# Deep pair-product kernel: the first chunk's field rows made on TensorE by 0/1 selection in place of loads

**Profiler page.** One profiled execution on the slowest core, in us unless ns is written; L12 is line 12 of the kernel. 1 busy time (PEld: TensorE's weight loads), 2 busy tenths in 40 slices (PEclk: granted clock), 3 DMA queues, 4 the chain that ended last, 5 costly groups with the idle time before them and its releaser, 6 DMA issues.

```text
span 554.4 us, 6315 instructions
## 1 busy us (share of the span) xinstructions
PE 546.4 (99%) x2041; PEld 383.6 (69%) x2041; DVE 529.1 (95%) x483; ACT 388.0 (70%) x431; POOL 519.2 (94%) x231
## 2 busy tenths in 40 slices
PE   8899999999999999999999999999999999999997
PEld 3346577777777777777777777777777777777765
DVE  5679999999999999999999999999999999999986
ACT  1456586867868687786867768687786867778664
POOL 0578899999999999999999999999999999999996
PEclk9999999999999999999999999999999999999999
DMA  8999391845828276491846738285491936737000
GB/s 339 379 390 400 148 340 51 345 161 195 322 85 313 122 286 241 151 365 25 328 166 220 298 115 312 101 306 211 159 360 40 334 144 233 294 103 267 10 2 9
DMA packets 23272, 120.17 MB, mean 217 GB/s; under 512 B 3392, under 2 KB 4364, under 8 KB 13000
## 3 DMA queue, kind: packets, MB, share of 16 engines
q1 hardware_dynamic: 22952, 119.51, 58.5%
q10 hardware_dynamic: 288, 0.26, 0.1%
HBM read 118.46 MB, written 1.31 MB: 216 GB/s over the span
## 4 chain that ended last, share of the span: by engine, by line
PE 84%; DMA 5%; DVE 4%; POOL 3%; issue 2%; ACT 1%; SPq 1%; DVEq 0%; ACTq 0%; POOLq 0%
PE z L723 84%; DMA w_exact<-w 2%; DMA rest_lo<-lo 2%; POOL lo L590 2%; DVE raw L505 1%; DVE d_raw L505 1%; DMA rest_tile<-rest_hi 1%; DVE lo L520 1%; DVE exact L505 1%; POOL lo L635 0%; ACT hi L768 0%; ACT maps L787 0%; POOL w_lo L604 0%; SPq L369 0%; DVE sums L536 0%
## 5 line engine op out<-in xcount | busy, mean ns | idle before, releaser
L590 POOL TENSOR_TENSOR lo<-raw,hi 128x1024 fp32r<-128x1024 f32 x212 | 501.9, 2426 | 8.6 <-ACT hi L768 7.7
L768 ACT ACTIVATE hi<-raw 128x1024 fp32r<-128x1024 f32 x212 | 223.4, 1061 | 120.0 <-DVE raw L505 108.0
L505 DVE TENSOR_TENSOR raw<-spread,maps 128x1024 f32<-128x1024 f32 x198 | 235.7, 1214 | 2.9 <-DMA spread<-x_spread 1.9
L723 PE MATMUL z<-hi,w_hi 128*128 128x512 f32 x576 | 229.0, 398 | 0.6 <-ACT hi L768 0.5
L723 PE MATMUL z<-hi,w_lo 128*128 128x512 f32 x544 | 214.5, 394 | 0.0
L723 PE MATMUL z<-lo,w_hi 128*128 128x512 f32 x576 | 195.6, 429 | 0.7 <-POOL lo L590 0.7
L723 PE MATMUL z<-exact,w_exact 128*128 128x512 f32 (+1 forms) x322 | 150.5, 594 | 1.6 <-DVE exact L505 1.3
L723 PEld LDWEIGHTS z<-lo,w_hi 128*128 128x128 f32 x576 | 108.0, 188 | 46.6 <-issue 21.5
L723 PEld LDWEIGHTS z<-hi,w_hi 128*128 128x128 f32 x576 | 108.1, 188 | 32.0 <-issue 3.6
L723 PEld LDWEIGHTS z<-hi,w_lo 128*128 128x128 f32 x544 | 102.0, 188 | 25.0 <-issue 0.5
L723 PEld LDWEIGHTS z<-exact,w_exact 128*128 128x128 f32 (+1 forms) x322 | 60.3, 189 | 54.5 <-issue 42.7
(11 more groups left out here) (27 smaller groups left out, 78.9 us busy)
## 6 DMA issues: line engine op xcount, KB each, us to landing
spread<-x_spread SPq DMA_DIRECT2D x80, 1024.0 KB, 6.3
fields<-x_fields SPq DMA_DIRECT2D x31, 512.0 KB, 6.2
fields<-x_fields SPq DMA_DIRECT2D x15, 768.0 KB, 4.5
w_exact<-w SPq DMA_DIRECT2D x10, 256.0 KB, 12.0
spread<-x_fields SPq DMA_DIRECT2D x1, 768.0 KB, 8.8
rest_tile<-rest_hi SPq DMA_DIRECT2D x30, 24.0 KB
raw<-w SPq DMA_DIRECT2D x1, 512.0 KB, 5.9
spread<-x_fields SPq DMA_DIRECT2D x1, 512.0 KB, 9.7
```

Source lines behind the costliest of these rows:

```text
L505: nc.vector.tensor_tensor(products, by_field, by[0:rows, :].unsqueeze(1).to_broadcast([rows, tiles, COLS]), ALU.mult).then_inc(ready, 1)
L590: nc.gpsimd.tensor_tensor(low_part(layer, c, k), raw[:, PLACE[S][layer, c, k] % RAW_RING, :, :], hi[:, place % HI_RING, :, :].bitcast(fp32 ...
L723: mm = nc.tensor.matmul(z_of(layer, c)[:, :], w[0:rows, :], part[0:rows, :], start=(step == FIRST_STEP[layer, c] and p == 0), stop=(step = ...
L768: nc.scalar.activation(hi[:, count % HI_RING, :, :], products, ACT.Copy).then_inc(hi_ready, 1)
```

**Starting point.**

| what | value |
|---|---|
| time, median of 3 runs | 556.65 us (556.65 to 556.74) |
| profiled execution: its time, and the span of its records | 556.52 us, 554.4 us |
| TensorE busy | 546.4 us (99%) |
| VectorE busy | 529.1 us (95%) |
| GpSimd busy | 519.2 us (94%) |
| ScalarE busy | 388.0 us (70%) |
| four warm-up matmuls on TensorE, at the start | 1.45 us to 7.88 us |
| DMA from 20 to 25 us of the span | mean busy share of the 16 engines 1.01, 408 GB/s |
| VectorE's waits for spread inputs in the first 80 us | 5.2 us before exact couples (4 waits), 1.9 us before others (3 waits) |
| TensorE, VectorE, GpSimd busy from 200 to 300 us | 100.00, 99.65, 99.89 us |

**Reference program.**

```python
x0 = inputs                      # [512, 39, 16]
xk = inputs
for idx, (W, b) in enumerate(params):        # W: [39, fields of xk, 128]
    z = jnp.einsum('bhd,bkd,hks->bsd', x0, xk, W) + b[None, :, None]
    z = jax.nn.relu(z)
    if idx != n_layers - 1:
        xk = z[:, :64, :]
        direct.append(z[:, 64:, :])
    else:
        direct.append(z)
logit = jnp.sum(jnp.concatenate(direct, axis=1), axis=-1)
```

**Change tried.** Of the first chunk only the left tile of layer 0 is still loaded, and of the second chunk's first five tiles likewise only the left one. The right tiles of three couples of the first chunk and of two couples of the second are made on TensorE: a matmul of a 0/1 matrix with the 39 rows of inputs copies the wanted row into each of 128 PSUM rows. For this x_both (103 rows, the 39 rows of both chunks twice, at rows 0 and 64) and picks (the 0/1 matrices of six tiles, 103 rows) are loaded. The first couple is selected in fp32 from the raw rows. For the others ScalarE rounds all 103 rows to fp32r, and VectorE (first chunk) or GpSimd (second) replaces rows 64 to 102 by the remainder, so that one fp32r matmul sums both parts. The products of VectorE then read the selected tiles from PSUM, in banks that other buffers use later. The first couple is multiplied tile by tile. GpSimd now adds the second part of layer 0's weights, which VectorE did. SyncE's quarters of layer 1 no longer wait for the early tiles' place.

```diff
+PICKED = TILES0 - 1
+PICK_ROWS = 64 + FIELDS
+PICKS = PICKED // 2 + EARLY
+
...
-    yield 0, 0, range(COUPLES[0])
+    for k in range(COUPLES[0]):
+        yield 0, 0, range(k, k + 1)
     yield 0, 1, range(EARLY)
...
-        early = spread[:, 3:5, :, :].rearrange("p q t c -> p (q t) c")[:, 0:1 + 2 * EARLY, :]
+        picking = spread[0:PICK_ROWS, SPREAD_RING - 1, :, :].rearrange("p t c -> p (t c)")
+        picks_raw = picking[:, 0:PICKED * 128].rearrange("p (t r) -> p t r", r=128)
+        x_raw = picking[:, PICKED * 128:PICKED * 128 + 2 * COLS].rearrange("p (a c) -> p a c", c=COLS)
...
+        picks_rounded = lo[0:PICK_ROWS, 0, :, :].rearrange("p t c -> p (t c)")[:, 0:PICKED * 128].rearrange(
+            "p (t r) -> p t r", r=128)
+        x_split = lo[0:PICK_ROWS, 1, :, :]
+        early_left = raw[:, 1, 1, :]
         direct = sb("direct", [128, 2, COLS])
...
-        z = [pb(f"z{n}", [128, COLS]) for n in range(3)]
-        maps1 = pb("maps1", [128, COLS])
-        maps2 = pb("maps2", [128, COLS])
-        copies = pb("copies", [128, COLS])
+        z0_bank = pb("z0", [128, COLS])
+        z2_bank = pb("z2", [128, COLS])
+        z1_copies = pb("z1_copies", [128, 2, COLS])
+        maps = pb("maps", [128, 2, COLS])
         d_raw = pb("d_raw", [128, 2, COLS])
+        z = [z0_bank, z1_copies[:, 0, :], z2_bank]
+        copies = z1_copies[:, 1, :]
+        maps1, maps2 = maps[:, 0, :], maps[:, 1, :]
+        picked_pairs = [pair[:, :, :] for pair in (d_raw, maps, z1_copies, d_raw, z1_copies)]
 
         w0_loaded = [sem(f"w0_loaded{p}") for p in range(W0_PARTS)]
         w0_rest_loaded = sem("w0_rest_loaded")
@@ -278,13 +295,21 @@
...
-                if c == 1:
+                if c <= 1:
 
                     if p == 1:
                         return
                     e = 1 if p == 0 else e
                 sp.dma_start(fields[:, a:e, :], x_fields[c, :, a:e, :]).then_inc(fields_loaded[p], 16)
 
-            def load_early(p):
-                a, e = FIELD_CUTS[p:p + 2]
-                sp.dma_start(early[:, a:e, :], x_fields[1, :, a:e, :]).then_inc(early_loaded[p], 16)
+            def load_x(c):
+                sp.dma_start(x_raw[:, c, :], x_both[:, c, :]).then_inc(x_loaded[c], 16)
 
             def store_rest():
 
...
-                elif slot in (3, 4):
-                    wait_multiplied(sp, 0, 1, EARLY - 1)
+                elif slot == SPREAD_RING - 1:
+                    sp.wait_ge(picked, PICKS)
                 sp.dma_start(spread[:, slot, :, :], x_spread[c, :, 4 * q:4 * q + 4, :]).then_inc(
...
+            load_x(0)
             load_fields(0, 0)
+            sp.dma_start(picks_raw[:, 2:, :], picks[:, 2:, :]).then_inc(picks_loaded[1], 16)
             sp.dma_start(w0_staged[:, W0_CUTS[1]:, :, :], w0[:, W0_CUTS[1]:, :, :]).then_inc(w0_loaded[1], 16)
-            load_fields(0, 1)
-            load_fields(0, 2)
+            load_x(1)
+            sp.dma_start(early_left, x_fields[1, :, 0, :]).then_inc(early_left_loaded, 16)
             sp.dma_start(w_exact[0][0:ROWS_REST, TILES0 - 1, :], w0_rest).then_inc(w0_rest_loaded, 16)
-            load_early(0)
-            load_early(1)
             for q in range(QUADS):
                 load_weights(1, q)
                 load_spread(0, q)
                 if q == REST_QUAD:
                     sp.dma_start(rest_fields, x_rest).then_inc(rest_fields_loaded, 16)
+            wait_multiplied(sp, 0, 0, COUPLES[0] - 1)
             load_fields(1, 0)
             load_fields(1, 2)
...
-                        if ahead:
-                            dve.wait_ge(early_loaded[k], 16)
+                        if c == 0 or ahead:
+                            if ahead:
+                                dve.wait_ge(early_left_loaded, 16)
+                            elif k == 0:
+                                dve.wait_ge(fields_loaded[0], 16)
+                            if not rest and (c, k) != (0, 0):
+                                dve.wait_ge(picked, (k if c == 0 else COUPLES[0] - 1 + k) + 1)
                         elif k < 3:
-                            dve.wait_ge(fields_loaded[k], (c if c and k == 1 else c + 1) * 16)
-                        by = early[:, 0, :] if ahead else copies if c else field_copies
+                            dve.wait_ge(fields_loaded[k], (c - 1 if k == 1 else c if k == 2 else c + 1) * 16)
+                        by = early_left if ahead else copies if c else field_copies
                         first = 0 if rest else 1 + 2 * k
-                        by_field = (early if ahead else fields)[0:rows, first:first + tiles, :]
+                        by_field = fields[0:rows, first:first + tiles, :]
+                        if (c == 0 or ahead) and not rest:
+                            by_field = picked_pairs[k if c == 0 else COUPLES[0] - 1 + k]
                     else:
                         rows = 128
                         slot, loads = quad(c, k // 2)
@@ -502,6 +534,13 @@
                         if count >= 1:
                             dve.wait_ge(d_lo_ready, count)
                         products, ready = d_raw[0:rows, 0:tiles, :], d_raw_ready
+                    if (layer, c, k) == (0, 0, 0):
...
+                    if (layer, c, k) == (0, 0, 0):
+                        dve.wait_ge(first_picked, 1)
+                        nc.vector.tensor_tensor(products[:, 0, :], by_field[:, 0, :], by, ALU.mult).then_inc(
+                            first_multiplied, 1)
+                        dve.wait_ge(picked, 1)
+                        nc.vector.tensor_tensor(products[:, 1, :], by_field[:, 1, :], by, ALU.mult).then_inc(ready, 1)
+                        continue
                     nc.vector.tensor_tensor(products, by_field,
...
+            def split_x0_lo():
+                dve.wait_ge(x_hi_ready, 1)
+                nc.vector.tensor_tensor(x_split[64:PICK_ROWS, 0, :], x_raw[64:PICK_ROWS, 0, :],
+                                        x_split[64:PICK_ROWS, 0, :].bitcast(fp32),
+                                        ALU.subtract).then_inc(x_lo_ready, 1)
 
             def multiply_rest():
                 dve.wait_ge(rest_fields_loaded, 16)
@@ -552,10 +597,9 @@
 
             nc.vector.memset(final[:, :], 0.0).then_inc(warm_ready, 1)
             nc.vector.memset(rest_tile[:, :].bitcast(fp32), 0.0).then_inc(rest_cleared, 1)
-            for p in range(W0_PARTS):
-                sum_weights0(p)
-                multiply(0, 0, range(p, p + 1))
-            multiply(0, 0, range(W0_PARTS, COUPLES[0]))
+            split_x0_lo()
+            sum_weights0_first()
+            multiply(0, 0, range(COUPLES[0]))
             multiply(0, 1, range(EARLY))
...
+            def split_x1_lo():
+                pool.wait_ge(x_hi_ready, 2)
+                nc.gpsimd.tensor_tensor(x_split[64:PICK_ROWS, 1, :], x_raw[64:PICK_ROWS, 1, :],
+                                        x_split[64:PICK_ROWS, 1, :].bitcast(fp32),
+                                        ALU.subtract).then_inc(x_lo_ready, 1)
+
+            def sum_weights0_second():
+                a, e = W0_CUTS[1:3]
+                pool.wait_ge(w0_loaded[1], 16)
+                nc.gpsimd.tensor_tensor(w_exact[0][:, a:e, :], w0_staged[:, a:e, 0, :], w0_staged[:, a:e, 1, :],
+                                        ALU.add).then_inc(w0_summed[1], 1)
+
+            sum_weights0_second()
+            pool.wait_ge(w0_summed[1], 1)
+            pool.wait_ge(x_lo_ready, 1)
+            split_x1_lo()
+            pool.wait_ge(picked, PICKS)
             weights_split_lo(1, 4 * REST_AT)
...
+            def pick(n):
+                c, k = divmod(n, COUPLES[0] - 1)
+                for t in range(2):
+                    if n == 0:
+                        mm = nc.tensor.matmul(picked_pairs[n][:, t, :], picks_raw[0:FIELDS, t, :], x_raw[0:FIELDS, 0, :],
+                                              start=True, stop=True)
+                        if t == 0:
+                            mm.then_inc(first_picked, 1)
+                    else:
+                        mm = nc.tensor.matmul(picked_pairs[n][:, t, :], picks_rounded[:, 2 * k + t, :],
+                                              x_split[:, c, :], start=True, stop=True)
+                mm.then_inc(picked, 1)
+
...
+                        if (layer, c, k, p) == (0, 0, 0, 1):
+                            pe.wait_ge(picks_ready, 1)
+                            pe.wait_ge(x_lo_ready, 1)
+                            pick(1)
+                            pe.wait_ge(exact_ready, 1)
...
-            contract(0, 0, range(COUPLES[0]))
+            pe.wait_ge(picks_loaded[0], 16)
+            pe.wait_ge(x_loaded[0], 16)
+            pick(0)
+            contract(0, 0, range(0, 1))
+            pick(2)
+            contract(0, 0, range(1, 2))
+            pe.wait_ge(picks_ready, 2)
+            pe.wait_ge(x_lo_ready, 2)
+            pick(3)
+            contract(0, 0, range(2, 3))
+            pick(4)
```

(55 more changed lines are left out.)

**Estimate beforehand.** The prediction took the full load queue and TensorE's exact passes to bound about 8 to 37 us, all three engines being full later. Layer 1 ending about 0.6 us later and the rest tile's wait going summed to about +0.4 us: 557.0 us, range 555.3 to 558.4.

**Effect.** The edit cost 5.0% of the run time.

The changed kernel takes 584.80 us (median of 5, 584.39 to 585.07) against 556.65 us (556.49 to 557.07). The ratio is 1.0503, 95% interval 1.0489 to 1.0518, so it is 28 us slower. The profiled execution has a span of 583.0 us, against 554.4 us.

A forecast was written before the change was run, and what follows sets the result against it.

The forecast's parts named there:

- the price of the loads: Start of the kernel: 1.9 MB less to load, 4.6 us at 408 GB/s, so spread inputs stop holding up layer 1.
- the sum: Whole kernel: later layer 1, the rest tile's wait gone, layer 2 still waiting for maps and a product: about +0.4 us.
- Layer 1 was to start near 21.0 us: Layer 1 on TensorE: starts 3.6 + 0.4 - 1.7 = 2.3 us later than 18.69 us.
- The maps behind layer 1: ScalarE's maps, at 37.06 us before: layer 1 ahead of them ends near 37.2 us, about 0.6 us later.
- Layer 2 was to start about 0.4 us later: Layer 2, first chunk: the rest tile's wait (0.42 us) goes, maps and a product still awaited; sum about +0.4 us.
- the work of the selection: TensorE ahead of layer 1: 4 exact passes (1.7 us) and 8 fp32r passes (1.9 us), 3.6 us in all.
- the gaps that it fills: TensorE from near 7.5 us to 18.69 us: 11.2 us for 9.5 us of passes, so 1.7 us of gaps go.
- its rival: VectorE's later waits for spread inputs end, VectorE and GpSimd set the pace: about 555.2 us; faster by over 0.2%: 0.24.

**Why the prediction was wrong: loads priced by bytes that ran on one DMA engine.**

The forecast was 557.0 us (555.3 to 558.4), practically no change from 556.65 us; the kernel took 584.80 us.

**The cause.** The change adds four loads (inputs and 0/1 matrices, 103 rows each), and they ran on one of the 16 DMA engines. In the changed kernel the DMA share was 0.07 at 25 GB/s from 6 to 16 us, against 1.01 at 408 GB/s in a full stretch of the kernel before: 408 / 16 = 25.5 GB/s, so the one engine ran at its normal rate. 0.74 MB at that rate are 29 us. With the rows padded by zeros from 103 to 112, and nothing else changed, the kernel took 556.09 us, some 28 us less; padded to 106 rows it took 569.74 us, with a share of 0.13. The Trainium skill, page "DMA: Bandwidth & Descriptors", section "Why a DMA increments its semaphore by 16 and not by 1", states that a DMA is split over the largest number of engines, up to 16, that divides the size of the slowest dimension (longer than 1) on both its sides. In these loads that dimension is the rows. By that rule 103 gives 1 engine, 106 gives 2 and 112 gives 16; the shares of 0.07 and 0.13 while these loads ran alone, and of 1.05 in the kernel padded to 112 with the other loads among them, agree.

**The step that failed** is the price of the loads: "1.9 MB less, 4.6 us at 408 GB/s". It counted the new loads by their bytes at the rate of a full queue, and took for granted that the rows had landed when the warm-up ended near 7.6 us. They were used from 16.5 us (first chunk) and 37.7 us (second chunk). The number that decided it, 103 rows, stood in the diff, and the forecast put no term on it.

**How the lateness reached the end.** It passed through to the end undiminished. The table takes the moment when ScalarE starts on layer 0's maps of the first chunk, and the span of the profiled execution:

| kernel | maps start, us | later than padded to 112 | span, us | longer than padded to 112 |
|---|---|---|---|---|
| selection, 112 rows | 18.11 | | 554.7 | |
| selection, 106 rows | 31.23 | 13.1 | 567.9 | 13.2 |
| selection, 103 rows, TensorE kept busy while it waits | 44.29 | 26.2 | 580.8 | 26.1 |
| selection, 103 rows (the change) | 46.41 | 28.3 | 583.0 | 28.3 |

Behind that point the three engines leave no room to catch up: from 200 to 500 us of the changed kernel TensorE, VectorE and GpSimd are each busy over 99% of the time. (In the kernel before these maps start at 14.54 us. In the padded kernel, which has all of the selection, they start 3.6 us later, and by the maps behind layer 1 only 0.6 us of that is left.)

**Loads behind them.** The kernel before with only the four 103-row loads added, unused, took 589.41 us, 32 us more than without, and the maps of layer 0 started at 44.92 us in place of 14.54 us. There VectorE waited 23.4 us for layer 0's weights and 12.1 us for field tiles, which are 128-row loads. SyncE took 11.76 us to issue one ordinary load behind the 103-row ones there, and 10.42 us in the changed kernel, against 0.43 us in the kernel padded to 112 rows. That an ordinary load's own sixteenth stands behind the 103-row loads in that one engine's queue fits this; no run looked at single engines.

**The clock.** While TensorE waited its granted clock fell to 0.50, which is the lower of its two levels, 1.2 GHz, and it was still 0.50 from 40 to 45 us, when it had work again. With 27 matmuls of zeros put into its waits it was 1.00 from 25 us on, and the kernel took 582.74 us, 2.1 us less (2.4 us when each is taken against the kernel before that was timed beside it). The last 103-row load was used 0.4 us later there (38.03 against 37.67 us), and from that point to the maps it took 6.3 us in place of 8.7 us. The low clock is a consequence of the late loads, and about 2 us of the 28.

**What held, and what did not.** With the rows padded to 112 the sum can be compared up to layer 2. Layer 1 was to start near 21.0 us: its first weight load started at 21.05 us. The maps behind layer 1 were to come 0.6 us later than the 37.06 us of before: 37.66 us. Layer 2 was to start about 0.4 us later than 39.91 us: its matmuls started at 40.34 us. So up to there the work of the selection and the gaps that it fills came out as they were priced. The step from there to the end is not borne out: the forecast was +0.4 us, and the padded kernel measured 0.12% faster than before (interval 0.02% to 0.21%), some 0.7 us. The forecast had named as its rival that VectorE's later waits for spread inputs end, which would give 555.2 us. In the padded kernel two of these waits (0.71 us before 52.27 us, 0.42 us before 55.04 us) are indeed gone, and a product of VectorE that started at 56.17 us before starts at 55.45 us. But that lead is lost again in the traces: a product that started at 510.18 us before starts at 510.44 us, and the profiled spans are 554.4 us before and 554.7 us padded. These two executions took 556.52 and 556.60 us, so they do not show the difference of the medians, and where it comes from stays open; no run was spent on it.

**What to carry to other kernels.**

Price a load by its number of rows before its bytes: look at the outermost dimension of every new load and at the largest number up to 16 that divides it. In these runs 103 rows (a prime, so 1) kept one sixteenth of the DMA engines busy, 106 rows (2) two sixteenths, and 112 rows (16) cost nothing that could be seen. Rows of zeros up to a multiple of 16 were the whole remedy. In the trace such a load shows as a stretch with a DMA share of one or two sixteenths while everyone waits, and as an issue instruction on the queue that takes microseconds. Such a load at the head of a queue also delays the ordinary ones behind it, so even a small load deserves a look at its rows wherever the start of a kernel is on the path.

**What the runs showed of the hardware that was not expected.**

- At a DMA share of 0.07, one engine's worth, these loads in pieces of 1 and 2 KB came at 25 GB/s, as fast as each of the 16 engines is in a full queue (408 GB/s at 1.01); at 0.13, two engines' worth, at 50 GB/s.
- Ordinary 128-row loads behind the 103-row ones are held up as well: the kernel before, with such loads added and unused, took 32 us more.
- An issue instruction of SyncE that took 0.43 us with 112-row loads ahead of it took 10.42 us behind the 103-row ones. SyncE issued its next load only then, at 16.99 us, so every load that had not been issued was late too.
